# Local attention stack: four value buffers, feed-forward products moved inside the step, Gelu from PSUM, rotations over two chunks

**Profiler page.** One profiled execution on the slowest core, in us unless ns is written; L12 is line 12 of the kernel. 1 busy time (PEld: TensorE's weight loads), 2 busy tenths in 40 slices (PEclk: granted clock), 3 DMA queues, 4 the chain that ended last, 5 costly groups with the idle time before them and its releaser, 6 DMA issues. The chain is left out here.

```text
span 7535.5 us, 214943 instructions
## 1 busy us (share of the span) xinstructions
PE 6244.3 (83%) x80192; PEld 3649.2 (48%) x80192; DVE 5230.2 (69%) x9914; ACT 4133.5 (55%) x8958; POOL 2519.5 (33%) x2311
## 2 busy tenths in 40 slices
PE   6888688888888888888888888868999958888888
PEld 3333355555555555555555555533444423334555
DVE  6556688888787787878787877877555466654444
ACT  3444466667666676666666666745344424444222
POOL 1000455555555555555555555530000010000000
PEclk8888799999999999999999999989999968888999
DMA  2100122222222222222222222214222220000000
GB/s 66 31 25 25 45 53 52 53 65 50 53 61 56 51 53 63 53 52 60 59 50 51 63 55 52 51 47 146 68 67 50 51 59 26 29 29 32 1 0 12
DMA packets 326507, 370.30 MB, mean 49 GB/s; under 512 B 80208, under 2 KB 219600, under 8 KB 325584
## 3 DMA queue, kind: packets, MB, share of 16 engines
q1 hardware_dynamic: 325584, 357.87, 18.6%
HBM read 115.64 MB, written 39.85 MB: 21 GB/s over the span
## 5 line engine op out<-in xcount | busy, mean ns | idle before, releaser
L1577 POOL TENSOR_TENSOR rot_local<-raw_local,tab_local 128x256 f32<-128x256 f32 x1536 | 1341.7, 904 | 467.4 <-ACT raw_local L1777 467.2
L1618 PE MATMUL pA_local<-wqkv_local,xsT_local 128*128 128x512 f32 x2304 | 1257.8, 647 | 94.4 <-issue 71.9
L1585 POOL TENSOR_TENSOR qk_local<-qk_local,inv_local 128x1024 f32<-128x1024 f32 x384 | 732.6, 1908 | 1105.1 <-DVE inv_local L1941 924.0
L1902 DVE TENSOR_TENSOR qk_local<-raw_local,tab_local 128x512 f32<-128x512 f32 x768 | 772.2, 1022 | 139.8 <-ACT raw_local L1777 139.2
L1777 ACT ACTIVATE raw_local<-pA_local 128x512 f32<-128x512 f32 x768 | 457.7, 621 | 640.1 <-PE pA_local L1618 614.4
L1812 ACT ACTIVATE pr_local<-pS_local,mx_local 128x64 f32<-128x64 f32 x3072 | 670.4, 338 | 221.4 <-DVE mx_local L1953 221.4
L1947 DVE TENSOR_TENSOR qk_local<-qk_local,rot_local 128x1024 f32<-128x1024 f32 x384 | 670.9, 1747 | 6.8 <-POOL rot_local L1577 0.9
L832 DVE TENSOR_REDUCE peaks_low_rank<-ring_low_rank 128x1 f32<-128x512 f32 (+3 forms) x608 | 399.5, 663 | 336.0 <-PE ring_low_rank L717 221.2
L1689 PE MATMUL pO_local<-aoT_local,wo_local 128*128 128x128 f32 x3072 | 424.8, 296 | 197.3 <-ACT aoT_local L1798 171.2
L1618 PEld LDWEIGHTS pA_local<-wqkv_local,xsT_local 128*128 128x128 f32 x2304 | 396.7, 205 | 389.2 <-issue 280.0
L920 ACT ACTIVATE prob_low_rank<-s_low_rank 128x1024 f32<-128x1024 f32 (+3 forms) x384 | 310.8, 811 | 496.8 <-PE s_low_rank L770 268.0
(11 more groups left out here) (406 smaller groups left out, 12784.8 us busy)
## 6 DMA issues: line engine op xcount, KB each, us to landing
v_local<-vt_local SPq DMA_DIRECT2D x3072, 64.0 KB
scratch_low<-split_low_rank SPq DMA_DIRECT2D x64, 384.0 KB, 2.6
k_low_rank<-scratch_low SPq DMA_DIRECT2D x128, 128.0 KB
q_low_rank<-scratch_low SPq DMA_DIRECT2D x32, 384.0 KB
k_mha<-scratch_mha SPq DMA_DIRECT2D x96, 96.0 KB
wqkv_local<-in_local_wqkv SPq DMA_DIRECT2D x36, 256.0 KB, 4.0
k_rope<-scratch_mha SPq DMA_DIRECT2D x96, 96.0 KB
q_low_rank<-scratch_low SPq DMA_DIRECT2D x32, 256.0 KB
```

The costliest lines, as they stand in the source:

```text
L1577: ins_ = pool.tensor_tensor(ro[:, :, m * half:(m + 1) * half], rw[:, :, (1 - m) * half:(2 - m) * half], sine, ALU.mult)
L1585: pool.tensor_tensor(part, part, inv[:, m, :].unsqueeze(2).broadcast_to([P, H, DH]), ALU.mult).then_inc(scaled[m].sem, 1)
L1618: pe.matmul(bank_of(now, "p", j)[:], xsT[a.s % 4][:, 0:P], wqkv[:, j * CW:(j + 1) * CW], start=True, stop=True) \
L1902: dve.tensor_tensor(qk[a.s % 2][:, j, :].rearrange("p (h d) -> p h d", d=DH), raw[:, j, :].rearrange("p (h d) -> p h d", d=DH), table, ALU ...
```

**Timings so far.**

| | us |
|---|---|
| Time, median of 3 (7507.96 to 7527.84) | 7512.24 |
| The profiled execution: time / span | 7537.46 / 7535.5 |
| TensorE matmul busy | 6244.3 (83%) |
| VectorE busy | 5230.2 (69%) |
| ScalarE busy | 4133.5 (55%) |
| GpSimd busy | 2519.5 (33%) |
| Stretch 855 to 5000 us (the local stack): length | 4145.00 |
| in it, PE / DVE / ACT / POOL busy | 3443.25 / 3299.88 / 2804.10 / 2383.54 |

**Reference program.**

```python
for i in range(DEPTH):        # DEPTH = 6, HEADS = 16, DIM_HEAD = 64, WINDOW = 32
    x = attn_layer(shift_tokens(x), Wqkv[i], q_scale[i], k_scale[i], Wo[i]) + x
    x = ffn_layer(shift_tokens(x), ln_g[i], ln_b[i], W1[i], b1[i], W2[i], b2[i]) + x

def attn_layer(x, ...):
    q, k, v = split(x @ Wqkv)                 # 16 heads of 64 each
    q, k = l2norm(q) * qs, l2norm(k) * ksc
    q = q * cos * scale + rotate_half(q) * sin * scale
    k = k * cos / scale + rotate_half(k) * sin / scale
    # each window of 32 rows looks at itself and at the window before it
    out = softmax(mask(q @ k.T * 8)) @ v
    return out @ Wo

def ffn_layer(x, g, bln, W1, b1, W2, b2):
    xn = (x - mu) / sqrt(var + 1e-5) * g + bln
    a, gate = split(xn @ W1 + b1)             # 341 columns each
    return a * gelu(gate) @ W2 + b2
```

**Modification.** The wide products leave the end of the step. TensorE issues the first two after the fifth projection and the third after the scores, and the sixth projection is last in the bank order. ScalarE applies Gelu with the bias straight from the PSUM bank to each chunk, in stage 1 instead of stage 2, with the Gelu table loaded ahead of it and the Exp table behind it. VectorE multiplies in place, in `gate`, two chunks ahead of the maxima and one behind them. The turns of stages 0 and 1 (`feed_first`) move ahead of the turn of q, and the eviction `xnT` moves up with them. There are four value buffers instead of two, with two semaphores for the window transfers, and each half of the windows waits for its own half of the values. GpSimd rotates two chunks in one pair of instructions.

```diff
+    def pair(self):
+
+        return Pair(self.n, self.s // 2)
+
     def group(self):
 
...
+
+
+class Pair:
+
+
+    def __init__(self, n, k):
+        self.turn, self.known = n * (TB // 2) + k, isinstance(n, int)
...
@@ -1359,15 +1370,14 @@
...
-        vt = [sb(f"vt{n}", [P, 2, CW]) for n in range(2)]
+        vt = [sb(f"vt{n}", [P, 2, CW]) for n in range(4)]
...
-        gate, hid = sb("gate", [P, NF, CW]), sb("hid", [P, NF, CW])
-        turn_table = sb("turn_table", [1, 1])
+        gate = sb("gate", [P, NF, CW])
...
@@ -1434,8 +1444,9 @@
...
-        FULL = [(s, k, j) for s in range(TB) for k, j in [("p", j) for j in range(6)] +
-                ([("f", f) for f in range(NF)] if s % 4 == 3 else [("f", NF + f) for f in range(NF)] if s % 4 == 0 else [])]
+        FULL = [(s, k, j) for s in range(TB) for k, j in [("p", j) for j in range(5)] +
+                ([("f", f) for f in range(NF)] if s % 4 == 3 else [("f", NF + f) for f in range(NF)] if s % 4 == 0 else []) +
+                [("p", 5)]]
...
-                    unit, sig, count = feed(there)[1], (gate_out, hid_ready)[j_ // NF], j_ % NF + 1
+                    unit, sig, count = feed(there)[1], (gelu_ready, hid_ready)[j_ // NF], j_ % NF + 1
...
@@ -1493,15 +1504,15 @@
 
             def windows(a):
 
-                need(sp, v_copied, a, 2)
                 need(sp, pv_done, a, -1)
-                now_, last = a.s % 2, (a.s + 1) % 2
+                now_, last, half = a.s % 4, (a.s + 3) % 4, a.s % 2
                 for h in range(2):
+                    need(sp, v_copied, a, h + 1)
                     for w in range(NWT):
-                        sp.dma_start(v2[now_][h * DH + WIN:(h + 1) * DH, w, :], vt[now_][w * WIN:(w + 1) * WIN, h, :]) \
-                            .then_inc(v_in.sem, 16)
+                        sp.dma_start(v2[half][h * DH + WIN:(h + 1) * DH, w, :], vt[now_][w * WIN:(w + 1) * WIN, h, :]) \
+                            .then_inc(v_in[half].sem, 16)
                         before = vt[now_][(w - 1) * WIN:w * WIN, h, :] if w else vt[last][P - WIN:P, h, :]
-                        sp.dma_start(v2[now_][h * DH:h * DH + WIN, w, :], before).then_inc(v_in.sem, 16)
+                        sp.dma_start(v2[half][h * DH:h * DH + WIN, w, :], before).then_inc(v_in[half].sem, 16)
...
             assert done + 1 == MADE
...
-            def rotate(a, j):
-                need(pool, raw_ready, a, j + 1)
-                need(pool, added[j // 2], a, 0)
-                if j == 0 and a.s == 0:
+            def rotate(a, op):
+                need(pool, raw_ready, a, 2 * op + 2)
+                need(pool, added[op], a, 0)
+                if op == 0 and a.s == 0:
                     need(pool, tabs, Layer(a.layer), 6)
-                rw = raw[:, j, :].rearrange("p (h d) -> p h d", d=DH)
-                ro = rot[:, j, :].rearrange("p (h d) -> p h d", d=DH)
+                rw = raw[:, 2 * op:2 * op + 2, :].rearrange("p a (h d) -> p (a h) d", d=DH)
+                ro = rot[:, 2 * op:2 * op + 2, :].rearrange("p a (h d) -> p (a h) d", d=DH)
                 half = DH // 2
                 for m in range(2):
-                    sine = tab[:, a.s, 2 * (j // 2) + 1, m * half:(m + 1) * half].unsqueeze(1).broadcast_to([P, CW // DH, half])
+                    sine = tab[:, a.s, 2 * op + 1, m * half:(m + 1) * half].unsqueeze(1).broadcast_to([P, H, half])
                     ins_ = pool.tensor_tensor(ro[:, :, m * half:(m + 1) * half], rw[:, :, (1 - m) * half:(2 - m) * half], sine,
                                               ALU.mult)
                 ins_.then_inc(rot_ready.sem, 1)
...
-                    for j in range(QKC):
-                        rotate(a, j)
+                    rotate(a, 0)
+                    rotate(a, 1)
...
             def mix(b2):
                 need(pe, PT_ready, b2, 2)
-                need(pe, v_in, b2, 16 * 16)
+                need(pe, v_in[b2.s % 2], b2.pair(), 16 * 16)
...
@@ -1730,6 +1739,8 @@
                     turn_weights(b2)
                 if a:
                     project_(now, 2)
+                if now.g and now.stage < 2:
+                    feed_first(now)
                 if b1:
                     turn_qk(b1, 0)
                 if b2:
@@ -1738,22 +1749,24 @@
                     project_(now, 3)
                 if b1:
                     turn_qk(b1, 1)
-                if now.g and now.stage < 2:
-                    feed_first(now)
                 if a:
                     project_(now, 4)
+                wide = now.g and now.stage in (1, 2)
+                if wide:
+                    feed_up(now, 0)
+                    feed_up(now, 1)
                 if b2:
                     turn_att(now)
                 if b1:
                     scores(b1)
+                if wide:
+                    feed_up(now, 2)
                 if now.g and now.stage == 3:
                     feed_first(now)
                 if b2:
                     attend_out(b2)
                 if a:
                     project_(now, 5)
-                if now.g:
-                    feed_last(now)
...
             def evict(now, j):
                 a = now.a
                 need(act, proj, a, j + 1)
-                need(act, rot_ready, a, j + 1 - QKC)
+                need(act, rot_ready, a, j // 2 + 1 - 2)
                 need(act, u_ready, a, j + 1 - QKC)
...
@@ -1800,8 +1813,13 @@
             def value(now, h):
                 a = now.a
                 need(act, proj, a, QKC + h + 1)
-                need(act, v_in, a, 0)
-                act.activation(vt[a.s % 2][:, h, :], bank_of(now, "p", QKC + h)[:], ACT.Copy).then_inc(v_copied.sem, 1)
+                need(act, v_in[(a.s + 1) % 2], a.back(3).pair(), 16 * 16)
+                act.activation(vt[a.s % 4][:, h, :], bank_of(now, "p", QKC + h)[:], ACT.Copy).then_inc(v_copied.sem, 1)
+
+            def gelu(now, f):
+                need(act, up, now.g, f + 1)
+                need(act, w2_done, now.g, 0)
+                act.activation(gate[:, f, :], bank_of(now, "f", f)[:], ACT.Gelu, bias=b1_[:, 1, f:f + 1]).then_inc(gelu_ready.sem, 1)
...
@@ -1822,6 +1840,10 @@
                 if a:
                     evict(now, 2)
                     square(a, 0)
+                if g and now.stage == 1:
+                    need(act, nT_done, g, 1)
+                    need(act, ffn_in, Layer(g.layer), 16 * 6)
+                    act.activation(xnT[:], pF[:], ACT.Identity, scale=gain[:], bias=shift_[:]).then_inc(xnT_ready.sem, 1)
                 if b1:
                     copy_qk(b1, 0)
                 if a:
@@ -1831,20 +1853,17 @@
                     copy_qk(b1, 1)
                 if a:
                     square(a, 2)
-                if g and now.stage == 1:
-                    need(act, nT_done, g, 1)
-                    need(act, ffn_in, Layer(g.layer), 16 * 6)
-                    act.activation(xnT[:], pF[:], ACT.Identity, scale=gain[:], bias=shift_[:]).then_inc(xnT_ready.sem, 1)
-                if a:
                     value(now, 0)
                     square(a, 3)
+                if g and now.stage == 1:
+                    act.preload_act_table(ACT.Gelu)
+                    gelu(now, 0)
+                    gelu(now, 1)
                 if b2:
                     copy_att(b2)
-                if g and now.stage == 2:
-                    need(act, gate_out, g, NF)
-                    act.activation(gate[:], gate[:], ACT.Gelu).then_inc(gelu_ready.sem, 1)
-
-                    act.activation(turn_table[:], c.ones[0:1, 0:1], ACT.Exp)
+                if g and now.stage == 1:
+                    gelu(now, 2)
+                    act.preload_act_table(ACT.Exp)
                 if a and (now.s < TB - 1 or more):
                     fetch(Tile_(a.n, a.s + 1) if now.s < TB - 1 else Tile_(a.n + 1, 0), later)
                 if b1:
@@ -1853,12 +1872,6 @@
                     value(now, 1)
                 if b1:
                     exponentials(b1, 1)
-                if g and now.stage == 1:
-                    for f in range(NF):
-                        need(act, up, g, f + 1)
-                        need(act, hid_ready, g, 0)
-                        act.activation(gate[:, f, :], bank_of(now, "f", f)[:], ACT.Identity, bias=b1_[:, 1, f:f + 1]) \
-                            .then_inc(gate_out.sem, 1)
 
             b1_ = b1
             act.preload_act_table(ACT.Exp)
@@ -1941,7 +1954,7 @@
                 ch.link(dve.scalar_tensor_tensor(out=flat, in0=turn_b[:], scalar=NEAR_B, in1=near[:], op0=ALU.subtract, op1=ALU.mult))
 
             def add_turned(a, m):
-                need(dve, rot_ready, a, 2 * m + 2)
+                need(dve, rot_ready, a, m + 1)
                 need(dve, u_ready, a, 2 * m + 2)
                 q = qk[a.s % 2][:, 2 * m:2 * m + 2, :]
                 dve.tensor_tensor(q, q, rot[:, 2 * m:2 * m + 2, :], ALU.add).then_inc(added[m].sem, 1)
@@ -1982,13 +1995,12 @@
```

(46 more changed lines are left out.)

**Outcome.** Run time went down by 2.5%.

The change took 7330.95 us (median of 4 runs, 7326.15 to 7332.8) against 7520.04 us of the kernel before, run beside it: 189 us less, a ratio of 0.9746 with a 95% interval of 0.9724 to 0.9768. It is faster, by little more than half of what was forecast.

A forecast was written before the change was run, and what follows sets the result against it. Scope: the local stack, about 4,100 us, where products and evictions alternating through two PSUM banks lengthen steps. Net 5.6 us a group, 48 times, 270 us, plus 60 us from buffers: 7512 - 330 = about 7,180 us, range 7,020 to 7,310.

The forecast's parts named there:

- TensorE stands ahead of the early turns of the normalized rows: Gate step: the turn of the normalized rows, now ahead of q's, makes TensorE wait about 4.1 us a group.
- The Gelus and their table loads hide behind that: Gate step: Gelus and table loads pass during TensorE's wait of about 4.1 us, so nothing is charged for them.
- 6.56 us of idle time at the end of the gate step: Gate step's end: ScalarE's idle time between exponentials and next eviction, 6.56 us a group, goes away.
- The step with the second half of the products: Step with hidden products: ScalarE's 3.85 us idle before the eviction goes, less 0.7 us given back.
- the 0.7 us charged for products ahead of the maxima: Same step: two hidden products (1.41 us) go ahead of the maxima while the big Gelu leaves; 0.7 us charged.
- Four value buffers: Value copy: its 240.6 us wait on window transfers goes; a quarter, 60 us, counted since VectorE is nearly full.
- The wide rotations: GpSimd: wider rotations save instructions on an engine that mostly waits for others; nothing on the path.
- The way to slower: Early wait (4.1 us), moved products (2), Gelus with loads (about 4) add up, step's end still waits: about 7,700 us; slower 0.07.

**Why the prediction was right in direction and wrong in size.**

The forecast was 7,180 us, with a range of 7,020 to 7,310; the kernel took 7330.95 us, just outside.

The main cause of what was measured: the change wins by taking the wait for the window transfers and the alternation of products and evictions out of the path, but in the gate step (the one step in four that carries the gate products) it wins nothing, because there TensorE stands 4.4 us for the normalized rows, whose turn was moved ahead of the turn of q. With the four buffers, their semaphores and the windows by halves alone, put into the kernel before, it took 7399.34 us, 119 us less. With the early turns put back behind the turn of k, and nothing else undone, the kernel took 7143.76 us, 187 us less. The wins belong together: when the value copy has to wait again for the window transfers of the tile before, all else of the change kept, the kernel took 7600.25 us, more than before the change.

Point by point:

- **TensorE stands ahead of the early turns of the normalized rows, forecast 4.1 us a group.** Right. The timeline shows an idle time of 4.37 us, and the gate step lost 4.15 us (26.31 to 22.16) when the turns went back.
- **"The Gelus and their table loads hide behind that", charged with nothing.** This is the step that failed: the overlap. The stall and the Gelus lie one after the other on the same chain, not side by side: the stall delays the scores; the third gate product is issued behind the scores; the third Gelu waits for it, a table load of 1.28 us follows, and then come the exponentials. With the stall taken away they start 18.23 us into the gate step (a median over the groups of the trace, as the others here), with the buffers alone on the kernel before 15.39 us: 2.8 us a group, given back for good. In part the maxima are later themselves: the first half was ready at 16.88 us, with the rotations chunk by chunk besides at 15.92 us, with the buffers alone at 15.23 us. But the exponentials started at 18.23 and 18.24 us with either form of the rotations, so ScalarE's order ends last. About 1.2 us are the table load: with both loads and the Gelu left out of the kernel after, the exponentials started at 21.10 us instead of 22.32 us, and the time fell by 40 us. No kernel was run with the third Gelu behind the exponentials, so what its place costs beyond the load stays open. The Trainium skill puts a load at about 1283 ns ("ScalarE: Activation LUTs", section "What ACT_TABLE_LOAD costs"); the trace agrees, with 1283 ns for each of the 48 at either line.
- **6.56 us of idle time at the end of the gate step.** Mis-sized, too large: it came from one step of 25.8 us. The mean gate step before lasted 24.37 us, and the exponentials end at a median of 19.27 us in it, so it was worth about 5.1 us. Together: 5.1 won, less 2.8 for the later start of the exponentials, less 4.15 for the stall, is 1.9 us longer, as measured (24.37 to 26.31); the forecast had 2.5 us shorter. The difference of 4.4 us, 48 times, is 210 us, more than the whole miss of about 150 us.
- **The step with the second half of the products, forecast 3.15 us shorter.** Right, 3.5 us (22.34 to 18.84). The exponentials end 19.0 us into it (mean) before and after, so the idle time behind them went whole, and the 0.7 us charged for products ahead of the maxima did not show.
- **Four value buffers, forecast to win a quarter of the 240.6 us that ScalarE waited for the window transfers, because VectorE is nearly full.** Mis-sized. The buffers alone won 119 us, half of the wait. The late value copy holds up the last square on ScalarE, and VectorE then waits for it before its last sum and the maxima: the page before has 123.8 us of VectorE waiting for the squares, with the buffers alone there are 1.3, and with the change 0.0. Busy for most of the stretch, VectorE was idle where the chain ran. That this term was too small by some 59 us hid a part of the miss, which is luck.
- **The wide rotations, "nothing on the path".** Nearly right in size, wrong in kind. They are a cost: chunk by chunk the kernel was 28 us faster, and 25 us with the turns late as well, both little above the noise. The product with the cosine on VectorE rose from 1022 to 1351 ns, 250 us of busy time, of which little showed. In the gate step with the turns late the first maxima were ready 1.0 us earlier without the wide rotations, and the exponentials did not move, because they waited for ScalarE.
- **The way to slower, in which the early wait, the moved products and the Gelus with their loads add up to about 10 us a group.** Right in kind for the gate step, where they add up to 7.0 us (4.15 and 2.8). But the end of the step no longer waits, and the other stages became shorter, so the kernel became faster all the same.

**What to carry to other kernels.**

An operation that is moved ahead in an in-order engine brings its wait along: before moving it, look in the trace for when its input is ready, not only for where the engine has room, and put it behind work that needs nothing from there. When two delays are found in a step, follow the semaphores from one to the other before letting one hide the other; here both lay on the path to the same exponentials. And take what a step is worth from its mean over all groups, not from one in the timeline.

**What the hardware showed beyond that.**

A longer instruction on GpSimd makes VectorE's instructions longer. The product with the cosine reads two operands from SBUF. Worked out from the start and end of every record (GpSimd's are rough in the profile): where none of GpSimd's instructions overlapped it by more than 0.05 us, it took 0.68 us, in the kernels before and after alike (80 and 27 of the 768). Where one did, it took 1.06 us on average in the kernel before, with rotations of 256 columns (904 ns each), and 1.38 us in the kernel after, with 512 columns (1691 ns each). So half the number of instructions on GpSimd, and 59 us less of its own busy time (1341.7 to 1282.3), cost VectorE 250 us of busy time. The Trainium skill says of the port pair of the two engines, in "SBUF — State Buffer", section "SBUF: two separate sides", that the one that starts first has it for its whole instruction and the other fully blocks, which includes products of VectorE with two SBUF inputs. The traces agree in the direction: the mean of the overlapped products grew with the length of the rotation.

The stall of TensorE also lowered its clock: the granted clock was 0.88 as the mean of the gate step, a mixture of the two levels of 1.2 and 2.4 GHz, against 1.00 on either side, and behind the stall the turns of the normalized rows took 392 ns on average, against 276 ns with the turns late. As a mean over all gate steps the granted clock was 0.91 in the kernel after, with 0.99 or more in the other three stages, and 1.00 with the turns late. Over 1500 to 4400 us it was 0.97 in the kernel after and 0.99 with the turns late; the kernel before had 0.96, so the change as a whole did not lower it.
